# Part 1 of the three-part split of q and k: cast by ScalarE in place of VectorE

**Profiler page.** One profiled execution on the slowest core, in us unless ns is written; L12 is line 12 of the kernel. 1 busy time (PEld: TensorE's weight loads), 2 busy tenths in 40 slices (PEclk: granted clock), 3 DMA queues, 4 the chain that ended last, 5 costly groups with the idle time before them and its releaser, 6 DMA issues.

```text
span 1002.3 us, 45715 instructions
## 1 busy us (share of the span) xinstructions
PE 916.5 (91%) x20179; PEld 524.5 (52%) x20179; DVE 818.2 (82%) x2053; ACT 756.7 (75%) x978; POOL 277.2 (28%) x261
## 2 busy tenths in 40 slices
PE   3678999999899998999899998989999999999996
PEld 1434455555456554555555554555555455555544
DVE  3888987989788997888898897979899899965634
ACT  2135787888777887788798887879797878898882
POOL 6110332314133141423223141322323131314211
PEclk8679999999899999999999999999999999999999
DMA  5364182657237262554828165381726582234240
GB/s 138 65 144 98 59 187 49 138 157 192 52 104 171 65 170 52 164 118 120 160 66 186 32 188 93 116 165 66 181 54 177 122 188 47 82 62 114 60 107 23
DMA packets 118967, 113.49 MB, mean 113 GB/s; under 512 B 15216, under 2 KB 110576, under 8 KB 118768
## 3 DMA queue, kind: packets, MB, share of 16 engines
q1 hardware_dynamic: 118768, 110.56, 46.1%
HBM read 55.22 MB, written 54.53 MB: 109 GB/s over the span
## 4 chain that ended last, share of the span: by engine, by line
PE 66%; DVE 10%; DMA 9%; ACT 5%; SPq 5%; issue 4%; POOL 1%; POOLq 0%; DVEq 0%; ACTq 0%
PE acc L785 21%; PE pool L767 13%; PE pool L629 12%; PE pool L691 5%; DVE rowmax L1132 5%; DMA stack_qa<-mturned 4%; PE pool L707 3%; PE pool L645 3%; PE pool L740 3%; ACT prob L981 3%; DMA scratch_qb<-parts_q 2%; SPq L1554 2%; PE pool L624 2%; SPq L1575 2%; PE pool L800 1%
## 5 line engine op out<-in xcount | busy, mean ns | idle before, releaser
L981 ACT ACTIVATE prob<-pool 128x1024 f32<-128x1024 f32 x576 | 564.5, 1029 | 118.9 <-PE pool L707 108.9
L1132 DVE TENSOR_REDUCE rowmax<-pool 128x2 f32<-128x1024 f32 (+7 forms) x480 | 359.6, 791 | 79.6 <-PE pool L707 77.7
L785 PE MATMUL acc<-prob,vals_a 128*32 128x512 f32 (+7 forms) x2048 | 169.6, 430 | 2.5 <-issue 1.9
L785 PE MATMUL acc<-prob,vals_b 128*32 128x512 f32 (+7 forms) x2048 | 161.8, 413 | 0.4 <-DVE turned_b L1171 0.4
L691 PE MATMUL pool<-stack_ka,stack_qa 48*64 48x512 bf16 (+7 forms) x2048 | 118.4, 302 | 27.5 <-issue 15.9
L767 PE MATMUL pool<-stack_qa,stack_ka 51*64 51x512 bf16 (+7 forms) x2048 | 115.8, 299 | 20.0 <-DMA stack_qa<-mturned 16.4
L707 PE MATMUL pool<-mask_t,ident_b 64*64 64x128 bf16 (+1 forms) x2304 | 130.4, 214 | 1.9 <-issue 1.9
L1376 POOL TENSOR_TENSOR rstd<-mv,minus_half 128x4 f32<-128x4 f32 x64 | 65.1, 1017 | 238.7 <-DVE mv L1086 238.4
L767 PE MATMUL pool<-stack_qb,stack_kb 48*64 48x512 bf16 (+7 forms) x2048 | 110.6, 292 | 7.3 <-ACT prob L981 2.5
L785 PEld LDWEIGHTS acc<-prob,vals_a 128*32 128x32 f32 x2048 | 54.8, 111 | 61.9 <-issue 45.5
L767 PEld LDWEIGHTS pool<-stack_qa,stack_ka 51*64 51x64 bf16 x2048 | 43.6, 107 | 81.6 <-issue 49.1
(11 more groups left out here) (135 smaller groups left out, 1354.7 us busy)
## 6 DMA issues: line engine op xcount, KB each, us to landing
stack_qa<-scratch_qa SPq DMA_DIRECT2D x64, 192.0 KB, 4.6
stack_ka<-scratch_ka SPq DMA_DIRECT2D x64, 192.0 KB, 5.1
stack_kb<-scratch_kb SPq DMA_DIRECT2D x64, 192.0 KB, 3.9
stack_qb<-scratch_qb SPq DMA_DIRECT2D x64, 192.0 KB, 4.7
scratch_qa<-parts_q SPq DMA_DIRECT2D x16, 384.0 KB, 2.6
scratch_ka<-parts_k SPq DMA_DIRECT2D x16, 384.0 KB, 3.1
scratch_qb<-parts_q SPq DMA_DIRECT2D x16, 384.0 KB, 2.5
scratch_kb<-parts_k SPq DMA_DIRECT2D x16, 384.0 KB, 3.2
```

Source lines behind the costliest of these rows:

```text
L785: last = eng.matmul(acc[32 * j:32 * j + 32, BLK * blk:T], vals[a][:, blk, GROUP * g + j, :], prob[n % NPROB][:, k, at:at + T - BLK * blk], ...
L981: eng.activation(prob[n % NPROB][:, :, :], place["unit", n][0][:, :, :], ACT.Exp, scale=scale).then_inc(S["exped"], 1)
L1132: last = eng.tensor_reduce(to, of, axis=AX.X, op=ALU.max)
```

**Old kernel.**

- time, median of 3: 1004.73 us (1002.25 to 1009.97)
- the profiled execution's own time, its span: 1004.1 us, 1002.3 us
- TensorE matmuls, busy: 916.5 us, 91%
- TensorE weight loads, busy: 524.5 us, 52%
- VectorE, busy: 818.2 us, 82%
- ScalarE, busy: 756.7 us, 75%
- GpSimd, busy: 277.2 us, 28%
- mean granted TensorE clock: 0.962 of full speed

**Computes.**

```python
# x: (16, 512, 128) float32; 16 heads of 8 in both attentions
x = x + attn_a(layernorm(x), W_dq, W_uq, W_dkv, W_uk, W_uv, W_o)   # causal, latent, softmax(q_lat @ c_kv.T / sqrt(8))
x = x + ffn(layernorm(x), W_r, W_k, W_v, mu_r, mu_k)               # sigmoid(xr W_r) * (relu(xk W_k)^2 W_v), xr, xk mix x with the token before
x = x + attn_b(layernorm(x), Wq, Wk, Wv, Wo)                       # causal, q and k normalised per head, softmax(8 * q @ k.T)
x = x + ffn(layernorm(x), W_r, W_k, W_v, mu_r, mu_k)
return x
```

**Patch.** The cast of `rest` to part 1 leaves VectorE's list and enters ScalarE's, in the same slot of the plan (the third of the four of a split). It waits for `rest` there. VectorE's wait for the writes of the split before goes with the cast; on ScalarE, part 0 of the same split has already waited for them. Who waits for part 1 (GpSimd's part 2, the write to DRAM) is as before.

```diff
@@ Scalar.split
                 eng.activation(parts[n][:, 0, :], ps[:, :], ACT.Copy).then_inc(S[f"part0_{n}{a}"], 1)
                 yield
                 yield
+                q.wait_ge(S[f"rest_{n}{a}"], b + 1)
+                eng.activation(parts[n][:, 1, :], rest[n][:, :], ACT.Copy).then_inc(S[f"part1_{n}{a}"], 1)
                 yield
                 yield
@@ Vector.split
                 q.wait_ge(S[f"part0_{n}{a}"], b + 1)
                 eng.tensor_tensor(rest[n][:, :], ps[:, :], parts[n][:, 0, :], ALU.subtract).then_inc(S[f"rest_{n}{a}"], 1)
                 yield
-                q.wait_ge(S[f"written_{n}{a_}"], 48 * (b_ + 1))
-                q.wait_ge(S[f"rest_{n}{a}"], b + 1)
-                eng.tensor_copy(parts[n][:, 1, :], rest[n][:, :]).then_inc(S[f"part1_{n}{a}"], 1)
                 yield
                 yield
```

**Forecast.** TensorE was taken to pace the kernel, at 66% of the chain that ended last. ScalarE's additions and later writes, +8 to +12 us, less 4 us for VectorE's relief, gave about +5 us: 1010 us, range 997 to 1024.

**Outcome.** The kernel now needs 0.74% more time.

The kernel after took 1009.36 us, the median of 20 runs (1000.32 to 1020.95), against 1003.5 us for the kernel before (20 runs, 994.92 to 1010.85). The ratio is 1.0074, 95% interval 1.0048 to 1.0101: about 7.4 us slower, a small but clear loss. The ratio is taken over fast executions alone (17 of the 20 after; the other three were slower by a state of the chip), so it isn't the quotient of the two medians, which are 5.9 us apart. The execution in the profile after took 1012.1 us (span 1010.3 us) at a mean granted clock of 0.964, against 0.962 before, so a lower clock does not explain the loss.

A forecast was written before the change was run, and what follows sets the result against it.

The forecast's parts named there:

- within 1%: Whole kernel: time within 1% of before, chance 0.50, against 0.16 for faster and 0.34 for slower by over 1%.
- The copies: ScalarE, before exponentials TensorE soon waits for: 64 added copies, about 0.5 us each, 32 us, counted at 15 to 20%.
- The wait for VectorE's subtraction: ScalarE, before the copy: held in order for rest about half a microsecond in perhaps half of 64 splits, 16 us.
- VectorE's relief: VectorE's split: 64 casts removed, 32.9 us, giving 4 us back by its share of the chain over busy time.
- Later writes: ScalarE before the next part 0: part 1, part 2 and writes may come later, adding 1 to 2 us.
- The strongest other side: VectorE, the fuller engine, returns a third or more of 32.9 us; copies fit ScalarE's idle time; about 993 us.

**Why the prediction was right in its time, and which terms of its sum the runs bear out.**

The main cause of the 0.74 per cent is the copy's own time on ScalarE. The copy added on ScalarE with VectorE untouched gave 1.0060 (1.0029 to 1.0092) of the time before. The changed kernel with that copy cut from 512 to 8 columns was at 0.9977 (0.9948 to 1.0006). A second full copy took it to 1.0264. That the time is lost where TensorE waits for exponentials is shown for the second copy only (the largest of TensorE's waits for them, ahead of score matmuls, was 34.2 us in total before and 43.4 us with two copies). With one copy that wait was 30.2 us, and only the exponentials' share of the chain of work that ended last, 3% before and 5% after, points there.

- **Direction and size.** The prediction was 1010 us, about 5 us slower, with "within 1%" likeliest. Its terms give +4 to +8 us, the middle of which is +6. Measured were 1009.36 us and a ratio of 1.0074, about 7.4 us. That TensorE sets the pace held: its share of the chain was 66% before and 65% after. The Trainium skill ("Perfetto Trace Analysis", section "Optimization Strategies") says, in other words, that where the matmul engine stands for other engines, the ones that block the critical path are to be made faster. By the chain before, VectorE 10% and ScalarE 5%, that would be VectorE first; here 17 us less of VectorE's casts brought 1.4 us (4.6 gained to 1.9 lost), so the runs don't show the gain.
- **The copies: right mechanism, priced low.** The prediction counted 15 to 20% of ScalarE's added time, so 5 to 6 us for 32 us of copies; no row gave that percentage. The measured price was 6.0 us for the copy added alone (2.9 to 9.2), about 22% of the 27.9 us by which its busy time grew (756.7 to 784.6). It was about 10 us (6 to 14) when the length of the copy was put back into the otherwise changed kernel, 44% of 22.2 us of busy time. The second copy, 30.4 us more busy time (784.2 to 814.6), cost 19 us (14 to 24), over 60%. The first two prices can't be told apart; the third is above the first. ScalarE's idle time before exponentials took up most of the first copy (118.9 us before, 97.7 us after) and almost nothing of the second (96.9 us). That this is why the price rises was not tested apart.
- **The wait for VectorE's subtraction: right size, not the main price.** The prediction estimated 16 us of waiting in half of 64 splits and counted it like work, 2 to 3 us. The trace has 14.6 us, in 19 waits. With the wait kept (15.3 us), VectorE relieved and only the copy shortened, the kernel was not slower than before. A copy without the wait cost 0.47 per cent (0.08 to 0.86) against 0.60 with it, which leaves anything up to 6 us for the wait. In the one place looked at, 0.54 us of waiting and the copy stood where ScalarE had been idle for 0.77 us for TensorE anyway, so that only 0.31 us was left as delay.
- **VectorE's relief: counted at 4 us, neither seen nor excluded.** The sum took the engine's share of the chain over its share of busy time. Relieving VectorE on top of the added copy took the ratio from 1.0060 to 1.0074; with the two intervals together that is anything from 2.7 us gained to 5.5 lost, and it holds the later part 1 as well. Cutting 17 us out of VectorE's casts gave 0.9986 (0.9954 to 1.0019), where the prediction's rate would give 2 us. What the trace of the changed kernel shows is where VectorE's time went: its waiting for TensorE before row maxima rose from 77.7 to 94.4 us.
- **Later writes: not the cause.** The prediction added 1 to 2 us because part 1 would come later and ScalarE would stand longer for the writes to DRAM before the first cast (part 0) of the next split. That wait fell from 11.4 to 1.4 us. With part 1 left to VectorE at its old time and only the copy added, the loss was nearly as large.
- **The strongest other side** was that VectorE, being the fuller engine, would pay back a third or more of 32.9 us. The premise was true in one direction only: 26.0 us of extra casts on VectorE cost 1.98 per cent (1.43 to 2.54), but taking casts away was worth nothing that can be measured. With the copy added in both kernels it gained at most 2.7 us by the intervals, where a third would be 11 us.

So the forecast time was right partly by luck. The runs put the copy's length at about 10 us where the sum had 5 to 6, and everything else together (the wait, the relief, the writes and what a copy of 8 columns still costs) at 2.3 us gained (5.2 gained to 0.6 lost), where the sum had between 1 us gained and 1 us lost. The shortfall in the one was in part made up by the other. How those 2.3 us divide between wait and relief stays open.

What stays open too is why VectorE is at such a knee, where more work costs three quarters of itself and less work brings no gain that can be measured. The traces show TensorE waiting longer for row maxima with more casts (18.5 to 27.4 us in one kind of wait), and TensorE's matmuls busy for 90 to 92% in every kernel. That without the casts TensorE's own work and ScalarE's exponentials end last instead fits this, but was only argued.

**What to carry to other kernels.**

Price work moved between two engines that feed a third by testing each engine in both directions: add the same work once and take it away once. A share of the critical chain is a price at one point only: it priced VectorE's time here at 12%, and 26.0 us more of it cost 76%. Before counting a copy or a wait that enters an in-order list, count the idle time before the next needed instruction: 21 of the first copy's 27.5 us came out of it, and 0.8 of the second's 30.4 us.

**What the runs showed that I had not expected.**

- The two directions differ greatly on VectorE: 26.0 us more busy time cost 20 us of kernel time, while 17 us less brought 1.4 us (4.6 gained to 1.9 lost).
- Equal additions on ScalarE did not cost the same: 7.4 us for the first (with VectorE's cast gone), 19 us (14 to 24) for the second.
- Small instructions keep much of their time. ScalarE's copy of 8 columns is recorded at 0.21 us against 0.63 us for 512, and VectorE's cast of 8 columns at 0.33 and 0.16 us against 0.58 and 0.44 us.
- The same cast is recorded longer where it stands right behind its subtraction. In the kernel before, 17 of the 32 casts of `rest_q` do, and they took 0.74 us on average (0.43 to 1.03); the other 15 took 0.42 us, as did a second cast of the same tile directly behind the first. So the mean over that group (0.58 us) hides two lengths. Why the one is longer was not tested.
